# Edge products of a graph layer split over the upper and lower half of the matmul array, with straight programs on every engine

### What does this kernel compute?

```python
h = jnp.maximum(_layernorm(x, axis=-1), 0.0)              # 6250 nodes x 64
row, col = src, dst                                       # 200000 edges, dst is sorted
msg = jnp.concatenate([h[col], edge_attr], axis=1)        # 128 wide
msg = jnp.maximum(msg @ W1a + b1a, 0.0) @ W1b + b1b       # 64 -> 64
summed = jax.ops.segment_sum(msg, row, num_segments=6250)
counts = jax.ops.segment_sum(jnp.ones(200000), row, num_segments=6250)
agg = summed / jnp.maximum(counts, 1.0)[:, None]
out = jnp.maximum(jnp.concatenate([h, agg], axis=1) @ W2a + b2a, 0.0) @ W2b + b2b
return x + out
```

### Which lines change?

The two `z` banks become one tensor of two banks. Sparse and dense groups now share both: a group's even tiles lie in one bank, its odd tiles in the other, sparse in the first 192 columns and dense in the next 192. Each pair's fp32 product becomes two, with 64 contracted rows and 64 streamed columns each: the even tile on partitions 0 to 63, the odd on 64 to 127. A correction becomes two matmuls of 192 columns, one per bank. ScalarE's relu reads across both banks. Because the first product of a group starts its banks anew, `z` of one kind now waits until the other kind's last split is done. The loop over 14 turns is unrolled on the four other engines too.

```diff
-        z_ps = [pb(f"z_ps{b}", [P, 512]) for b in range(2)]
+        z_both = pb("z_ps", [P, 2, 512])
+        z_ps = [z_both[:, b, :] for b in range(2)]
...
+        def z_half(kind, i):
+            return z_ps[i][:, kind * PAIRS_G * D:(kind + 1) * PAIRS_G * D]
+
+        def z_rows(kind):
+            return z_both[:, :, kind * PAIRS_G * D:(kind + 1) * PAIRS_G * D].rearrange("p i (j d) -> p j i d", d=D)
+
+        def in_pairs(rows):
+            return rows.rearrange("p (j i) d -> p j i d", i=2)
...
-                cycles(sp, cycle)
+                cycles(sp, cycle, straight=True)
...
-                    cycles(pool, cycle)
+                    cycles(pool, cycle, straight=True)
...
-                        z = z_ps[kind][:, 0:TPG * D].rearrange("p (t d) -> p t d", d=D)
-                        nc.scalar.activation(r3[kind][:, :, PARTS[r]:PARTS[r] + D], z, ACT.Relu).then_inc(split_ready[kind], 1)
+                        nc.scalar.activation(in_pairs(r3[kind][:, :, PARTS[r]:PARTS[r] + D]), z_rows(kind),
+                                             ACT.Relu).then_inc(split_ready[kind], 1)
...
-                    cycles(act, cycle)
+                    cycles(act, cycle, straight=True)
...
-                    cycles(dve, cycle)
+                    cycles(dve, cycle, straight=True)
...
-                def z(kind, g):
+                def z(kind, g, other):
                     slot = g.mod(RING[kind])
                     pe.wait_ge(et_in[kind][slot], g.div(RING[kind]).times(16, 16))
+                    if other is not None:
+                        pe.wait_ge(split_ready[1 - kind], done(other))
                     for j in range(PAIRS_G):
-                        nc.tensor.matmul(z_ps[kind][:, j * P:(j + 1) * P], et[kind][:, slot, j * P:(j + 1) * P],
-                                         wts[:, C_W1A_BOT:C_W1A_BOT + P], start=j == 0, stop=True, skip_group_check=True)
+                        for i in range(2):
+                            on = slice(i * D, (i + 1) * D)
+                            nc.tensor.matmul(z_half(kind, i)[:, j * D:(j + 1) * D], et[kind][on, slot, j * P:(j + 1) * P],
+                                             wts[on, C_W1A_BOT + i * D:C_W1A_BOT + (i + 1) * D], start=j == 0, stop=True,
+                                             skip_group_check=True)
                     pe.wait_ge(wp_in[kind][slot], g.div(RING[kind]).times(16 * SIDES, 16 * SIDES))
                     pe.wait_ge(hot_ready[kind], done(g.value(1)))
                     for k in range(TPG):
-                        t = nc.tensor.matmul(z_ps[kind][:, k * D:(k + 1) * D], hots[kind][:, g.mod(2), k * P:(k + 1) * P],
+                        t = nc.tensor.matmul(z_half(kind, k % 2)[:, k // 2 * D:(k // 2 + 1) * D], hots[kind][:, g.mod(2), k * P:(k + 1) * P],
                                              wp[kind][:, slot, k // SUB, :], start=False, stop=True, skip_group_check=True)
                     t.then_inc(z_ready[kind], 1)
...
-                    nc.tensor.matmul(z_ps[kind][:, 0:TPG * D], minus_b[:], halves(kind)[:, :, PARTS[r]:PARTS[r] + D],
-                                     start=False, stop=True, skip_group_check=True).then_inc(z_ready[kind], 1)
+                    for i in range(2):
+                        t = nc.tensor.matmul(z_half(kind, i), minus_b[:], halves(kind)[:, i::2, PARTS[r]:PARTS[r] + D],
+                                             start=False, stop=True, skip_group_check=True)
+                    t.then_inc(z_ready[kind], 1)
...
-                        z(S, s.plus(1))
+                        z(S, s.plus(1), 3 * min(t.base + 1, DG))
...
-                        z(DN, t.plus(1))
+                        z(DN, t.plus(1), min(s.base + n + 1, SPARSE))
```

More of the change, by code:

```diff
@@ L1019, in add @@
                         slot = 2 if kind == DN else g.mod(2)
-                        z = z_ps[kind][:, 0:TPG * D].rearrange("p (t d) -> p t d", d=D)
+                        z = z_rows(kind)
                         dve.wait_ge(z_ready[kind], done(g.times(READS[kind], 1)))
@@ L1025, in add @@
                                 dve.wait_ge(zsum_ready[kind], done(g.times(3, c)))
-                            nc.vector.tensor_tensor(z, z, grow[:, slot, :, c, :], ALU.add).then_inc(zsum_ready[kind], 1)
+                            nc.vector.tensor_tensor(z, z, in_pairs(grow[:, slot, :, c, :]), ALU.add).then_inc(zsum_ready[kind], 1)
                     def same_slots(t):
@@ L1284, in u @@
                     ins.then_inc(u_raw, 1)
-                for kind in (S, DN):
-                    z(kind, Count(0))
+                z(S, Count(0), None)
+                z(DN, Count(0), 1)
                 for r in range(2):
```

### Where does the old version spend its time?

One profiled execution on the slowest core, in us unless ns is written; L12 is line 12 of the kernel. 1 busy time (PEld: TensorE's weight loads), 2 busy tenths in 40 slices (PEclk: granted clock), 3 DMA queues, 4 the chain that ended last, 5 costly groups with the idle time before them and its releaser, 6 DMA issues. The chain is left out here.

```text
span 1680.8 us, 85691 instructions
## 1 busy us (share of the span) xinstructions
PE 1522.4 (91%) x31952; PEld 1436.3 (85%) x31952; DVE 1448.2 (86%) x4839; ACT 1078.8 (64%) x2247; POOL 1156.0 (69%) x764
## 2 busy tenths in 40 slices
PE   4378999999999999999999999999999999999966
PEld 3267998999999899898999999998999999998964
DVE  7836889989899898998989989899898988989958
ACT  5176676666666666666666666666676666666603
POOL 5144668767687676876768767677677776767771
PEclk9689999999999999999999999999999999999987
DMA  5644666756677565675666766577566676666642
GB/s 175 228 92 88 105 106 110 115 102 107 101 112 118 102 105 99 112 117 104 105 104 107 123 100 109 98 111 117 102 115 104 106 110 112 110 100 106 109 89 90
DMA packets 274438, 185.85 MB, mean 111 GB/s; under 512 B 186143, under 2 KB 270364, under 8 KB 273241
## 3 DMA queue, kind: packets, MB, share of 16 engines
q1 hardware_dynamic: 173350, 151.95, 36.9%
q0 software_dynamic: 100656, 28.30, 24.6%
HBM read 146.95 MB, written 33.17 MB: 107 GB/s over the span
## 5 line engine op out<-in xcount | busy, mean ns | idle before, releaser
L540 POOL DMA_INDIRECT sums<-vv,sidx x696 | 1108.9, 1593 | 465.9 <-DVE sidx L945 211.2
L1273 PE MATMUL l_ps<-area 128*128 128x64 bf16 (+1 forms) x21750 | 823.3, 193 | 7.3 <-DVE area L968 6.2
L717 ACT ACTIVATE area<-l_ps 64x392 bf16<-64x392 f32 x1450 | 711.6, 491 | 156.7 <-PE l_ps L1259 125.3
L1273 PEld LDWEIGHTS l_ps<-area 128*128 128x128 bf16 x21750 | 772.7, 98 | 34.5 <-DVE area L968 9.0
L968 DVE TENSOR_SCALAR area<-iota,local 128x640 bf16<-128x640 int16 x1450 | 498.8, 407 | 48.1 <-issue 43.0
L1259 PE MATMUL l_ps<-r_d,oh 128*128 128x196 bf16 x4350 | 501.9, 250 | 21.4 <-issue 12.0
L1259 PEld LDWEIGHTS l_ps<-r_d,oh 128*128 128x128 bf16 x4350 | 347.3, 97 | 34.8 <-issue 16.0
L700 ACT ACTIVATE r_d<-z_ps 128x384 f32<-128x384 f32 x438 | 214.8, 490 | 210.7 <-PE z_ps L1235 196.6
L953 DVE TENSOR_SCALAR oh<-iota,rank 128x640 bf16<-128x640 int16 x876 | 297.6, 407 | 0.0
L975 DVE TENSOR_TENSOR dense<-l_ps,dense 128x325 f32<-128x325 f32 x290 | 141.9, 489 | 89.5 <-PE l_ps L1273 86.8
L1235 PE MATMUL z_ps<-r_d,minus_b 128*128 128x384 bf16 x292 | 99.8, 342 | 50.4 <-ACT r_d L700 29.6
(11 more groups left out here) (133 smaller groups left out, 773.0 us busy)
## 6 DMA issues: line engine op xcount, KB each, us to landing
ids_s<-ids SPq DMA_DIRECT2D x238, 192.0 KB
et_d<-in_e_t SPq DMA_DIRECT2D x148, 192.0 KB
ids_d<-ids SPq DMA_DIRECT2D x148, 192.0 KB
et_s<-in_e_t SPq DMA_DIRECT2D x119, 192.0 KB
sums<-vv,sidx POOLq DMA_INDIRECT x696
sums<-dense POOLq DMA_DIRECT2D x3, 1657.5 KB
wp_d<-p_table SPq DMA_DIRECT2D x296, 15.8 KB
wp_s<-p_table SPq DMA_DIRECT2D x238, 15.8 KB
```

Source lines behind the costliest of these rows:

```text
L540: nc.gpsimd.indirect_dma_start(out=sums[t][:, :], out_offset=bass.IndirectOffsetOnAxis(ap=index, axis=0), in_=rows, in_offset=None, comput ...
L717: ins = nc.scalar.activation(routed[on, t.div(MACRO).mod(2), first:second + 1:second - first, t.mod(MACRO), :], bank[on, :, :], ACT.Copy)
L1273: ins = nc.tensor.matmul(l2_ps[h][:, u * W:u * W + w], oh2[:, g, u * P:(u + 1) * P], rows[:, PARTS[r]:PARTS[r] + w], start=g % MACRO == 0 ...
```

### How long did it take before?

| | |
|---|---|
| time, median of 3 runs | 1682.07 us (1680.47 to 1686.08) |
| profiled execution, time | 1682.48 us |
| its span | 1680.8 us |
| TensorE matmul busy | 1522.4 us (91%), 31952 matmuls |
| TensorE weight loads busy | 1436.3 us (85%) |
| VectorE busy | 1448.2 us (86%) |
| ScalarE busy | 1078.8 us (64%) |
| GpSimd busy | 1156.0 us (69%) |
| granted TensorE clock, mean | 0.977 |

### What did the forecast say?

The prediction took TensorE to bound the edge loop. From 1682 us it added 26 for height switches and 5 for split corrections, and took off 8 for straight programs: 1705 us, range 1625 to 1820.

### Did it help?

New time over old: 1.0103, so slower.

The changed kernel takes 1700.54 us (median of 10 runs, 1695.56 to 1704.28) against 1682.9 us for the kernel before in the same comparisons: ratio 1.0103, 95% interval 1.0084 to 1.0123. It is 1.0% slower, 18 us. The profiled execution took 1700.65 us, its span is 1698.9 us, the mean granted clock 0.974 (before 0.977).

A forecast was written before the change was run, and what follows sets the result against it.

The forecast's parts named there:

- TensorE sets the time, so its own time passes to the end: Edge loop: TensorE bounds it, its waits add up to 58 us, so changes of its time reach the end nearly whole.
- The weight loads set the pace of an fp32 product, so fewer streamed columns gain nothing: Edge products: fp32 weight loads, about 0.11 us apart, set the pace; the change doubles them from six to twelve.
- Whether loads of the two halves run side by side: Edge products: 0.66 us each if half-height loads run side by side; 1.3 us if they follow one another, adding 160 us.
- The switch between full and half height: Each of 262 edge products: losing part of the 0.16 us record overlap twice costs 0.1 us, 26 us in all.
- The two-part corrections: Corrections: splitting each into two instructions adds little, perhaps 5 us.
- The new wait of one kind for the other's last split, mostly covered: Sparse product: its new wait for the dense group's last split is mostly covered by the combine before it.
- Straight programs give back 5 to 10 us, since the other engines rarely hold TensorE up: Other engines' unrolled loops: dropping loop and register work on engines that rarely hold TensorE up gives 5 to 10 us back.

### Why the prediction came near, and which of its terms were wrong

The main cause of the outcome: for each of the 262 edge products the change from full-height to half-height matmuls and back costs TensorE about 0.21 us, some 55 us in all, and the straight programs give about 36 us back. With the half-height products alone the kernel took 1725.9 us against 1684.2 us; with the straight programs alone 1648.1 us; with both 1700.5 us against 1682.9 us, 3.2% more than with the straight programs alone. The forecast of 1705 us was right in direction and, by luck, nearly in size: two of its terms were about half and a quarter of what they are, and the errors cancelled. It summed 1682 + 26 + 5 - 8; with what the runs showed the sum is 1682 + 55 + 0 - 36 = 1701.

- **TensorE sets the time, so its own time passes to the end.** Right. With the straight programs as the base, the products made TensorE 55.6 us busier (1509.7 to 1565.3 us) and the span 52.5 us longer. The rival idea, that TensorE's waits for ScalarE would swallow half of it, fell: only 3 us of idle time went. With the loops left in, TensorE was 51 us busier and the span 44 us longer.

- **The weight loads set the pace of an fp32 product, so fewer streamed columns gain nothing.** Right on the columns. Six products on all 128 rows with 64 columns each took 12 x 0.109 = 1.31 us, where three with 128 columns had taken 0.69 us, and the kernel took 1780 us in its one run. The weight-load engine hardly paused in it (10 us in all before the products), which fits the loads as the pace; another fixed cost of each product was not ruled out. The two rows that told it beforehand were of a product that streams a single column: its fp32 loads last 192 ns and follow one another at about 0.11 us, the same as where 128 columns are streamed.

- **Whether loads of the two halves run side by side.** Left open in the forecast, with 0.66 or 1.3 us for a product. They do: 3144 half-height loads of 188 to 190 ns cover 199.5 us, as 1572 full ones did (198.8 us). The Trainium skill's page "TensorEngine Tiling (Array Packing)", section "Key Properties", says that different tiles can load weights and multiply in parallel; the trace agrees. What it could not give here is a gain, since twice as many loads, two at a time, are as long as before.

- **The switch between full and half height: estimated at 0.1 us a product, 26 us.** The mechanism was right and the term was mis-sized; it is 0.21 us, 55 us. The estimate took it that the switch loses part of the 0.16 us by which records of successive lines overlap, at both ends of a product. In one dense cycle this overlap fell to 0.07 us at either end, so more than half of it went each time, and the product itself ran 0.04 us longer (0.89 against 0.85 us). On the weight-load engine the first loads of a product now come after a pause (0.17 us in that cycle, 45 us in all, against 3 before the change), and the first loads of the one-hot products come 0.06 us after the product's last load has ended, where they had started 0.08 us before that (20 us idle in all, against 5). A kernel with the products on all 128 rows, but with the same two banks, the same new wait and the same bf16 matmuls behind them, had only 10 and 1 us of these pauses. A kernel with the same instructions in an order that changes height six times a group instead of twice was 94.5 us slower still (one run of each, profiled), with 111.5 us more busy time: 0.21 us for each further way there and back. The same section of this page of the Trainium skill says that a change of tiling mode drains TensorE; the idle load engine at both ends agrees.

- **The two-part corrections: 5 us.** No row had priced it, and it cost nothing to be seen: TensorE was busy 99.8 us with all corrections as single matmuls of 384 columns and 99.3 us as two of 192 each.

- **The new wait of one kind for the other's last split, mostly covered.** Right: at most 8.4 us between 200 and 1580 us.

- **Straight programs give back 5 to 10 us, since the other engines rarely hold TensorE up.** No row had priced this, and it was wrong by a factor of four: 36 us on the kernel before (ratio 0.9789, 0.9772 to 0.9807), and still 25 us where the half-height products are in (1725.9 to 1700.5 us). VectorE is the reason: with its loop alone unrolled the kernel fell by 28 us (0.9842), with the other three loops unrolled and VectorE's left it did not move (1.0006). Once in each turn of its loop VectorE stood still twice, 1.8 us before the first instruction of the body and 1.3 us before the fourth in one such turn, 43 us between 200 and 1580 us. With VectorE's loop go 60 of the 180 packets of the smaller instruction queue, with the other three loops 11. The Trainium skill's page "Runtime: NRT & Kernel Launch", section "Instruction fetch mechanics", says that a taken branch to code outside the fetched window has to fetch it first; the gaps and the packets agree. No run separates such a fetch from the loop's other work at its head.

- **What the reasoning overlooked.** It took TensorE's waits for VectorE, 6 us by name, for all that VectorE's delays cost. But VectorE was 86% busy, and 3 us lost at the head of a turn are caught up only later: in three turns of the kernel before, VectorE was 98% busy in 10 us that began 5 to 6 us behind the second gap, and TensorE was idle for 1.1, 1.1 and 0.8 us of them, against a mean of 0.45 us in 10 us. That accounts for only part of the 28 us; how the rest reaches TensorE has not been followed. In the profiled executions with all loops unrolled TensorE's idle time falls by 21.7 us and its busy time by 12.7 us. On the weight-load engine, whose records are shorter (98 ns against 193 ns for the sums by node), 32.0 of the same 34.4 us are idle time, so the 12.7 us are probably pauses that overlapping matmul records hide. Why the other three loops add 8 us once VectorE's is gone (the intervals of 0.9789 and 0.9842 do not meet), when they are worth nothing before, stays open.

### What carries over to other kernels?

Before cutting a product's streamed columns, see what paces it: a row with a much smaller product of the same type, here one column, shows what of its price does not hang on the columns. A few half-height matmuls between full-height ones pay for the switch in both directions; more of them per switch, or a split that leaves fewer loads, might earn it back, which was not tried here. And look for idle time with no releaser that returns once per turn of a loop: on VectorE, 86% busy here, it cost 28 us where the waits that name it came to 6 us.

### What was not expected of the hardware?

- Two fp32 weight loads on the upper and lower 64 rows run fully side by side, each as long as a full one (188 ns against 192 ns), with nothing gained from the halved height.
- Going from full-height to half-height matmuls and back costs TensorE 0.21 us of busy time, read twice: 55.6 us over 262 products, and 111.5 us over twice as many further round trips when the one-hot matmuls were put between the products.
- The return to the head of a long loop cost VectorE 3.3 us a turn in the mean (43.0 us in 13 turns), in two pieces with three instructions between them; unrolling it took 28 us off 1686 us.
